# A transformer layer on eight cores: projection groups shifted by a third of a head, output weights in other buffers, two steps of the O-projection issued later

### Which function is being tuned?

```python
def reference(x, w_q, w_k, w_v, w_o, w_gate, w_up, w_down):   # x: 4 x 2048 x 2048, float32
    y = _layernorm(x)
    q, k, v = (y @ w.T split into 16 heads of 128 for w in (w_q, w_k, w_v))
    p = softmax(q @ k^T / sqrt(128))
    x = x + _layernorm((p @ v) @ w_o.T)
    z = _layernorm(x)
    gated = silu(z @ w_gate.T) * (z @ w_up.T)                  # hidden size 8192
    return x + _layernorm(gated @ w_down.T)
```

### What was edited?

- Of a head's six projection groups, the last two (keys 1024 to 2047) move from the head before into the head itself, ahead of the first four groups of the next head. Every step has six fillers. The last head then has two K groups and two O-projection groups of 14 matmuls, 60 fillers in all.
- The fourth quarter of the output weights is loaded in four pieces, three into the buffers of the Q and K weights as they fall dead; the first three gate and up weights get buffers of their own.
- The O-projection's groups 6 and 7 take banks 0 and 1; five instead of six groups are begun ahead of the last head's result.
- The second normalization of a row block is split off as `o_norm` and issued two groups later; the transposes begin at group 10 instead of 8, and ten of them run among the first feed-forward groups. `XN3` has three slots instead of two.

```diff
-    TC1 = at("tc1", LN1T_O + 49152, 1024, BF16)
...
-          at("wo2", VT_O + 32768, 8192, BF16), at("wo3", LN1T_O, 8192, BF16)]
+          at("wo2", VT_O + 32768, 8192, BF16)]
+    WOL = [at("wo12", W_O + 8192, 2048, BF16), at("wo13", W_O, 2048, BF16),
+           at("wo14", LN1T_O + 12288, 2048, BF16), at("wo15", W_O + 4096, 2048, BF16)]
     XR = at("xr", LN1T_O + 16384, 6144, F32)
-    XN3 = at("xn3", LN1T_O + 40960, 4096, BF16)
+    XN3 = at("xn3", LN1T_O + 40960, 6144, BF16)
...
+    WX = [at("wx%d" % i, LN1T_O + 4096 * i, 2048, BF16) for i in range(3)]
...
-        tc = TC0 if h < H - 1 else TC1
-        if r == 0 and h == H - 1:
-            wt("v", w_done[2 * H - 1])
         wt("v", tree_tok[n // 2])
-        part = tadd((tc if r == 0 else TA).r(0, 1024), TA.r(0, 1024), TB.r(0, 1024), vT)
+        part = tadd((TC0 if r == 0 else TA).r(0, 1024), TA.r(0, 1024), TB.r(0, 1024), vT)
         if r == 0:
             return
         wt("v", part)
         if r == 1 and h >= 1:
             wt("v", den_tok[(h - 1, 1)])
-        sum_tok[h] = tadd(RB.r(0, 1024), (tc if r == 1 else RB).r(0, 1024), TA.r(0, 1024), vR)
+        sum_tok[h] = tadd(RB.r(0, 1024), (TC0 if r == 1 else RB).r(0, 1024), TA.r(0, 1024), vR)
...
-    OB = [6, 7, 2, 3, 4, 5]
+    def wo_last(kc, tok):
+        wt("g", tok)
+        wo_in[kc] = dma("g", WOL[kc - 12].r(0, 2048), wo[kc, :, :], dWO[kc - 9])
+
+    def wo_at(kc, j):
+        return WO[kc // 4].r((kc % 4) * 2048 + j * 512, 512) if kc < 12 else WOL[kc - 12].r(j * 512, 512)
+
     o_pe = {}
 
+    def o_bank(n):
+        if n in (6, 7):
+            return n - 6
+        return [6, 7, 2, 3, 4, 5][(n if n < 6 else n - 8) % 6]
+
     def oproj(n, kc):
 
         qc, j = n // 4, n % 4
-        b = OB[n % 6]
+        b = o_bank(n)
         if kc == 0:
             wt("t", bank_free[b])
-        wt("t", wo_in[kc // 4], o_tok[(kc, 0 if qc < 4 else 1)])
+        wt("t", wo_in[kc // 4 if kc < 12 else kc], o_tok[(kc, 0 if qc < 4 else 1)])
         tok = mm(PS.r(b * 512, 512), OT.r(kc * 1024 + qc * 128, 128),
-                 WO[kc // 4].r((kc % 4) * 2048 + j * 512, 512), kc == 0, kc == NKC - 1,
+                 wo_at(kc, j), kc == 0, kc == NKC - 1,
...
-    for gi in range(6):
+    for gi in range(4):
         for _ in proj_group(0, gi):
             pass
-
-    FILL = [6, 5, 5, 6, 5, 5, 8, 8, 6, 5, 5, 6, 5, 5, 8, 8]
+    w_load(3)
+
+    def fill_of(h):
+
+        for hh, gi in ((h, 4), (h, 5), (h + 1, 0), (h + 1, 1), (h + 1, 2), (h + 1, 3)):
+            if hh == H:
+                break
+            yield from proj_group(hh, gi)
+            if gi == 5 and h + 2 < H:
+                w_load(2 * h + 4)
+            if gi == 1 and h + 2 < H:
+                w_load(2 * h + 5)
+            if gi == 5 and h == H - 2:
+                wo_last(12, w_done[2 * h + 1])
+            if gi == 1 and h == H - 2:
+                wo_last(13, w_done[2 * h + 2])
+            if gi == 5 and h == H - 1:
+                wo_last(14, w_done[2 * h + 1])
+                wo_last(15, w_done[2 * h + 1])
+        if h == H - 1:
+            for n in (0, 1):
+                for kc in range(14):
+                    oproj(n, kc)
+                    yield
+
+    FILL = [6, 6, 6, 6, 6, 6, 6, 6, 6, 6, 6, 6, 6, 6, 6, 6]
+    LASTFILL = [4, 4, 4, 4, 4, 4, 4, 4, 3, 4, 3, 4, 3, 4, 3, 4]
     for h in range(H):
-        if h + 2 < H:
-            if h == 0:
-                w_load(3)
-            w_load(2 * h + 4)
-        if h + 1 < H:
-            def fill_of(h=h):
-                for gi in range(6):
-                    for _ in proj_group(h + 1, gi):
-                        yield
-            fills = FILL
-        else:
-            def fill_of():
-                for n in (0, 1):
-                    for kc in range(12):
-                        oproj(n, kc)
-                        yield
-            fills = [2, 2, 2, 2, 2, 1, 1, 0, 1, 1, 1, 1, 2, 2, 2, 2]
-        fill = fill_of()
+        fills = FILL if h < H - 1 else LASTFILL
+        fill = fill_of(h)
         for i in range(16):
             scores(h, i)
             if h >= 1 and i in (3, 6):
-                if h + 1 < H:
-                    denominators(h - 1, 0 if i == 3 else 1, next_bank())
-                else:
-                    denominators(h - 1, 0 if i == 3 else 1, 7)
+                denominators(h - 1, 0 if i == 3 else 1, next_bank())
             for _ in range(fills[i]):
                 next(fill, None)
             if i >= 2:
@@ -505,30 +521,21 @@
                 pv(h - 1, 14 + i)
             if i % 2:
                 tree(h, i)
-            if i == 6 and 1 <= h and h + 2 < H:
-                w_load(2 * h + 5)
-            elif i == 6 and h == 0:
-                w_load(5)
             if i == 1 and h in (4, 8, 12):
                 wo_load(h // 4 - 1, pv_tok[16 * h - 1])
         next(fill, None)
-        if h == H - 2:
-            wo_load(3, w_done[2 * H - 1])
-
-
-    for kc in range(12, 15):
-        oproj(0, kc)
+
+
+    oproj(0, 14)
     pv(H - 1, 14)
-    for kc in range(12, 15):
-        oproj(1, kc)
+    oproj(1, 14)
     pv(H - 1, 15)
     for n in (2, 3):
         for kc in range(15):
             oproj(n, kc)
         denominators(H - 1, n - 2, n - 2)
-    for n in (4, 5):
-        for kc in range(15):
-            oproj(n, kc)
+    for kc in range(15):
+        oproj(4, kc)
...
+    def o_norm(qc):
+        sl = qc % 3
         row_rstd(1, row_aggr(1))
-        if qc >= 2:
-            wt("v", t3_pe[qc - 2])
+        if qc >= 3:
+            wt("v", t3_pe[qc - 3])
         n3_tok[qc] = op("v", lambda e: e.tensor_scalar(
-            XN3.r(p * 2048, 2048), XR.r(sl * 2048, 2048), MV.r(2, 1), SDV.r(3, 1),
+            XN3.r(sl * 2048, 2048), XR.r(sl * 2048, 2048), MV.r(2, 1), SDV.r(3, 1),
             ALU.subtract, ALU.mult), vN3)
         if qc + 3 < NQC:
             xr_load(qc + 3)
...
+    def we_buf(m):
+        return WX[m] if m < 3 else WE[m % 6]
+
     def we_load(m, tok=None):
-        wt("g", tok, we_done.get(m - 6))
+        wt("g", tok, we_done.get(m - 6) if m >= 9 else None)
         src = wg if m % 2 == 0 else wu
...
-    for n in range(6):
+    for n in range(5):
         oproj(n, 15)
         o_stats(n)
         if n == 3:
             o_chain(0)
-    for n in range(6, 4 * NQC):
+    t3_at = [(qc, q) for qc in range(NQC) for q in range(4)]
+    for n in range(5, 4 * NQC):
         qc, j = n // 4, n % 4
-        if qc >= 2:
-            t3(qc - 2, j)
+        if n >= 10:
+            t3(*t3_at.pop(0))
         for kc in range(NKC):
             oproj(n, kc)
         o_stats(n)
+        if j == 1:
+            o_norm(qc - 1)
         if j == 3:
             o_chain(qc)
-    for m in range(3, 6):
+    o_norm(NQC - 1)
+    for m in range(3, 9):
...
-    tq = 0
     for hf in range(2):
         for hc in range(3):
+            if hf == 0 and hc:
+                t3(*t3_at.pop(0))
             gb = eproj(hc, 0, hf, B6)
-            if hf == 0 and hc < 2:
-                t3(6, tq)
-                tq += 1
+            if hf == 0:
+                t3(*t3_at.pop(0))
             ub = eproj(hc, 1, hf, B6)
-            if hf == 0 and hc < 2:
-                t3(6, tq)
-                tq += 1
+            if hf == 0:
+                t3(*t3_at.pop(0))
             gated(hc, hf, gb, ub)
         if hf == 0:
-            for q in range(4):
-                t3(7, q)
-    for m in range(6, 12):
+            while t3_at:
+                t3(*t3_at.pop(0))
+    for m in range(9, 12):
```

More of the change, by code:

```diff
@@ L338, in build_nc @@
     tO = C("tO")
-    dWO = [C("dWO%d" % i) for i in range(4)]
+    dWO = [C("dWO%d" % i) for i in range(7)]
     k_sb, q_sb = {}, {}
@@ L540, in build_nc @@
     sT3 = C("sT3")
-    dWE = [C("dWE%d" % i) for i in range(6)]
+    dWE = [C("dWE%d" % i) for i in range(9)]
     xr_in, x2_st, n3_tok, t3_pe, add_tok = {}, {}, {}, {}, {}
@@ L608, in t3 @@
             kc = 4 * q + i
-            tok = mm(PS.r(b * 512 + i * 128, 128), XN3.r((qc % 2) * 2048 + kc * 128, 128),
+            tok = mm(PS.r(b * 512 + i * 128, 128), XN3.r((qc % 3) * 2048 + kc * 128, 128),
                      IDENT.r(0, 128), True, True, tT3 if i == 3 else None)
@@ L617, in build_nc @@
     we_in, we_done = {}, {}
+    def we_buf(m):
+        return WX[m] if m < 3 else WE[m % 6]
     def we_load(m, tok=None):
-        wt("g", tok, we_done.get(m - 6))
+        wt("g", tok, we_done.get(m - 6) if m >= 9 else None)
         src = wg if m % 2 == 0 else wu
-        we_in[m] = dma("g", WE[m % 6].r(0, 2048), src[m // 2, :, :], dWE[m % 6])
+        we_in[m] = dma("g", we_buf(m).r(0, 2048), src[m // 2, :, :], dWE[m if m < 3 else 3 + m % 6])
     for qc in range(3):
@@ L659, in eproj @@
             last = kc == NKC - 1
-            tok = mm(PS.r(b * 512, 512), WE[m % 6].r(kc * 128, 128),
+            tok = mm(PS.r(b * 512, 512), we_buf(m).r(kc * 128, 128),
                      LN3T.r(kc * 1024 + hf * 512, 512), kc == 0, last, tE if last else None)
```

### Where does the old version spend its time?

The page is one execution under the profiler, slowest core; times in us unless marked ns, Lnnn a source line. Parts: engine busy times, 40 slices in busy tenths (PEclk is TensorE's granted clock), DMA queues, the critical chain, the costliest instruction groups (busy, mean ns, idle before and its releaser), DMA issues.

```text
span 2354.5 us, 26957 instructions; the slowest of 8 cores (2333.1 to 2354.5 us)
## 1 busy us (share of the span) xinstructions
PE 2285.1 (97%) x10656; PEld 1034.9 (44%) x10656; DVE 575.4 (24%) x771; ACT 584.7 (25%) x781; POOL 130.8 (6%) x249
## 2 busy tenths in 40 slices
PE   4999999999999989999999999999999999999997
PEld 2444444444444434444444444444444444444443
DVE  4510034554554565510110110011001100000005
ACT  2421166666666642220000000000000000000003
POOL 1000000000000000000000000000000000000000
PEclk9999999999999988889999999999999999999999
DMA  9530021322323053154444444444444474435473
GB/s 229 156 59 14 9 36 28 63 37 35 56 36 63 10 125 135 72 99 74 79 75 78 76 77 77 76 77 75 79 74 80 73 131 75 77 67 87 75 179 143
DMA packets 43852, 186.34 MB, mean 79 GB/s; under 512 B 4816, under 2 KB 4816, under 8 KB 37584
## 3 DMA queue, kind: packets, MB, share of 16 engines
q0 software_dynamic: 36816, 134.27, 34.5%
q1 hardware_dynamic: 6912, 50.33, 6.1%
HBM read 302.06 MB, written 16.78 MB: 135 GB/s over the span
## 4 chain that ended last, share of the span: by engine, by line
PE 90%; DVE 3%; ACT 2%; DMA 2%; issue 2%; DVEq 0%; POOL 0%; ACTq 0%; SPq 0%; POOLq 0%
PE ps L162 90%; DMA wvs<-wv 1%; DMA xs<-xb 1%; DVE x L789 1%; ACT tt L165 0%; ACT pt L165 0%; ACT qt L168 0%; DVE rec L441 0%; DVE st L557 0%; DVE st L583 0%; ACT x L165 0%; ACT pvc L168 0%; ACT sdv L165 0%; ACT ln3t L168 0%; DVE fs L771 0%
## 5 line engine op out<-in xcount | busy, mean ns | idle before, releaser
L162 PE MATMUL ps<-ln3t,we 128*128 128x512 bf16 x4096 | 893.0, 381 | 0.8 <-ACT ln3t L168 0.8
L162 PEld LDWEIGHTS ps<-ln3t,we 128*128 128x128 bf16 x4096 | 402.4, 98 | 488.8 <-issue 25.8
L162 PE MATMUL ps<-ln1t,w 128*128 128x512 bf16 x1536 | 370.7, 379 | 3.0 <-ACT qt L168 3.0
L165 ACT ACTIVATE pt<-ps,kon 128x1024 bf16<-128x1024 f32 x256 | 284.7, 1114 | 191.8 <-PE ps L162 191.5
L165 ACT ACTIVATE sil<-ps 128x512 f32<-128x512 f32 x128 | 76.4, 597 | 789.5 <-PE ps L162 789.4
L162 PE MATMUL ps<-wvs,ln1t 128*128 128x512 bf16 x1024 | 227.1, 383 | 6.0 <-DMA wvs<-wv 6.0
L162 PEld LDWEIGHTS ps<-ln1t,w 128*128 128x128 bf16 x1536 | 148.2, 98 | 189.5 <-issue 14.7
L162 PE MATMUL ps<-ring,ga 128*128 128x512 bf16 x1024 | 222.1, 379 | 1.4 <-DVE gb L670 1.0
L162 PE MATMUL ps<-ring,gb 128*128 128x512 bf16 x1024 | 221.7, 379 | 0.0
L162 PEld LDWEIGHTS ps<-wvs,ln1t 128*128 128x128 bf16 x1024 | 100.4, 99 | 125.8 <-issue 10.7
L162 PE MATMUL ps<-pt,vt 128*128 128x512 bf16 x512 | 153.7, 382 | 0.7 <-ACT pvc L168 0.7
(11 more groups left out here) (50 smaller groups left out, 853.0 us busy)
## 6 DMA issues: line engine op xcount, KB each, us to landing
we<-wg POOLq DMA_DIRECT2D x64, 512.0 KB, 6.0
we<-wu POOLq DMA_DIRECT2D x64, 512.0 KB, 6.0
ring<-wd POOLq DMA_DIRECT2D x64, 512.0 KB, 6.1
xs<-xb SPq DMA_DIRECT2D x16, 1024.0 KB, 8.9
wvs<-wv POOLq DMA_DIRECT2D x16, 512.0 KB, 15.3
w<-wq POOLq DMA_DIRECT2D x16, 512.0 KB, 5.1
w<-wk POOLq DMA_DIRECT2D x16, 512.0 KB, 5.2
wo<-wo POOLq DMA_DIRECT2D x4, 2048.0 KB, 16.1
```

The costliest lines, as they stand in the source:

```text
L162: return op("t", lambda e: e.matmul(dst, lhsT, rhs, start=start, stop=stop), ctr)
L165: return op("s", lambda e: e.activation(dst, src, fn, bias=bias, scale=scale), ctr)
```

### What were the times without the change?

| | |
|---|---|
| time, median of 3 runs | 2342.87 us (2342.86 to 2342.87) |
| the profiled execution's own time | 2356.09 us |
| span of its slowest core (4) | 2354.5 us, mean granted clock 0.980 |
| spans of the others | 2333.1 (core 6) to 2354.4 us (core 5), clock 0.980 to 0.994 |
| TensorE busy | 2285.1 us, 97% of the span |
| VectorE, ScalarE, GpSimd busy | 575.4, 584.7, 130.8 us |
| share of the chain that ended last | TensorE 90%, VectorE 3%, ScalarE 2%, DMA 2% |

### Faster or slower?

New time over old: 1.0026, so close to no change.

The changed kernel takes 2349.94 us against 2342.87 us (medians of 13 runs each). In some runs of either kernel cores of one die were granted a lower clock, so every comparison here uses undisturbed executions, or dies of one, in which each core's mean clock was 0.9885 or more. Over these the ratio is 1.0026 with an interval of 1.0018 to 1.0035: about 6 us slower, where 7 us faster was forecast.

The account below looks back on a forecast made before the run. The prediction took TensorE to bound the kernel, its matmuls unchanged, so only idle time and clock could move. New stalls of 22 us less savings of about 29 us gave -7 us: 2336 us, range 2326 to 2346.

Parts of the forecast that it names:

- the term of the heads: Heads 1 to 14: a new stall of 1.55 us in each of 14 heads, 22 us, less 2.4 us of Q-copy waits.
- the saving in the O-projection: O-projection and behind: waits of 5.2 us (first normalization chain) and 13.9 us (transposes) and 3.4 us of clock go.
- The stall in a head: Step 5, heads 1 to 14: first Q group waits 1.55 us for the second K group's bank, its copy behind the exponential.
- The small waits for Q copies go with the old pattern: In the heads: TensorE's small waits for copies of Q, 2.4 us in all, were to disappear.
- the whole 5.2 us: O-projection: TensorE's wait for the first normalization chain, 5.2 us, was to be covered by groups 5 to 7.
- 13.9 us of waits at the transposes: Transposes behind the O-projection: their copies no longer queue on ScalarE behind the second square root, saving 13.9 us.
- 3.4 us of clock: Clock dip behind a long wait, 0.66 over 10 us, costs 3.4 us and should go too.
- the O-projection's groups 5 to 7: O-projection: these groups, about 10 us, were to cover the first normalization chain's wait of 5.2 us.
- the 4.0 us forecast: Last head: the fillers last until the reciprocal is done, so TensorE's wait of 4.0 us for it goes.
- The rival that was feared: Heads 1 to 14: each stall also lowers the clock, 3.4 us each, 48 us in all, 2384 us; slower had chance 0.16.
- the forecast's reason against its rival: Against a clock lowered by the heads' stalls: waits of 2.3 us had left core 6's clock at full.

### Why was the prediction wrong?

The main cause of the slowdown is a stall that the change puts into each of 14 heads: the first Q projection group asks for the PSUM bank that the second K group has just filled, while the copy that frees it stands behind an exponential on ScalarE. TensorE loses 1.80 us at it. A head grew from 35.41 to 37.28 us, 26 us in 14 heads. With only the banks of the denominators changed so that the Q group gets the other bank, the kernel took 2321.3 us, 28 us less than the changed kernel (2349.1 us) and 22 us less than before. With the fillers of steps 3 to 6 as 7, 7, 5, 5 instead of 6 each, so that the copy goes ahead of the exponential, and the banks left as they were, it took 2328.2 us.

The prediction named this stall, its place and its releaser, and judged rightly that TensorE can't fill it. It said minus 7 us because two steps failed: the term of the heads was too small (+19 us forecast, +26 measured), and the saving in the O-projection was counted in full, as if the new order had no waits of its own (-22.5 us forecast, -13.4 measured). The measured column takes mean core spans, 2339.2 us before and 2345.2 us after; the last head is what remains:

| stage | forecast, us | measured, us | how measured |
|---|---|---|---|
| heads 1 to 14 | +21.7 - 2.4 = +19.3 | +26.2 | 14 x (37.28 - 35.41) |
| O-projection and behind | -5.2 - 13.9 - 3.4 = -22.5 | -13.4 | 2325.8 - 2339.2, a run with the heads put back as before |
| last head | -4.0 | -6.8 | what remains of +6.0 |
| sum | -7 | +6.0 | 2345.2 - 2339.2 |

- **The stall in a head was sized 1.55 us, and costs 1.80.** The forecast took the copy's end as the restart, and left out that TensorE goes on 0.26 us later. That is 3.5 us over 14 heads.
- **"The small waits for Q copies go with the old pattern" was wrong.** The forecast took 2.4 us off for them. A wait of 0.22 us stands in front of the first denominator of a head after the change too; it is for a K copy now. The same rotation that was followed for the Q group would have shown it.
- **The O-projection's saving was the step with the largest error, 9 us.** The forecast took off the whole 5.2 us that TensorE waited for the first normalization chain, 13.9 us of waits at the transposes and 3.4 us of clock, and looked for no wait in the new order. The transposes' waits went. But groups 6 and 7 now sit in banks 0 and 1, which the first transpose wants, and the last block sits in banks 2 to 5, which the first feed-forward group wants. TensorE waits 3.2 us for the chain at both places and on most cores runs slower behind them, on core 2 16 matmuls in 5.2 to 5.3 instead of 3.6 us, some 1.7 us each time: 2 x (3.2 + 1.7), about 10 us given back. So nothing of the 3.4 us of clock was saved. Core 2 of the changed kernel, by time (start, us, instruction [idle before, releaser]):

```profile
885.64 21.75 PE L164 MATMUL ps<-wo,ot 128*128 128x512 bf16 x100
910.57 0.38 PE L164 MATMUL ps<-ident,xn 128*128 128x128 bf16 x4 [3.19 <-ACT tt L167]
910.79 5.30 PE L164 MATMUL ps<-wo,ot 128*128 128x512 bf16 x16
...
996.53 5.22 PE L164 MATMUL ps<-ln3t,wx 128*128 128x512 bf16 x16 [3.22 <-ACT tt L167]
```

- **That the O-projection's groups 5 to 7, about 10 us of matmuls, cover the first chain was only half right.** The wait for the first chain is gone, but VectorE takes the statistics of groups 6 and 7 after the first chain and its second normalization, so the second chain is late in its turn. The lines below are VectorE of the changed kernel on core 2 (start, us, instruction): TensorE had ended group 7 at about 900.5 us, two groups of 3.46 us ahead of 907.4, where its run of 100 matmuls above ends, and its statistics come 5 us later.

```profile
901.87 1.28 DVE L564 BATCH_NORM_STATS2 st<-ps 128x6 f32<-128x512 f32 x2
...
904.27 1.34 DVE L608 TENSOR_SCALAR xn<-xr,mv,sdv 128x2048 bf16<-128x2048 f32 x1
905.54 1.29 DVE L564 BATCH_NORM_STATS2 st<-ps 128x6 f32<-128x512 f32 x2
```

- **The last head gave back more than the 4.0 us forecast.** The forecast counted only the wait for the reciprocal. On core 2 a wait of 0.65 us went with it, and so did slower matmuls behind it: two took 0.85 us where they take 0.43 at full clock, and the granted clock was 0.66 over 10 us. Core 6 stayed at 1.00 there, so this part differs by core. The run with another bank for the denominators bears the size out: its mean core span is 2318.2 us, 21.0 less than before, of which 13.4 are the O-projection's and 1.0 the heads' (35.34 instead of 35.41 us), which leaves 6.6. Core 2 before the change:

```profile
843.86 0.59 PE L162 MATMUL ps<-wo,ot 128*128 128x512 bf16 x1 [4.01 <-DVE rec L441]
844.24 1.06 PE L162 MATMUL ps<-pt,vt 128*128 128x512 bf16 x2
845.09 1.06 PE L162 MATMUL ps<-qt,kt 128*128 128x512 bf16 x2
```

- **The rival that was feared, a clock lowered by each stall in a head, didn't come.** Between 300 and 855 us core 2 was granted 1.00 throughout, and so were the other seven.

```profile
300.00:855.00 555.00, 528.75 (x2421) 233.36 (x2419) 266.54 (x281) 327.34 (x345) 18.18 (x33) 1.00 0.24 41
```

The second of the two waits of 3.2 us is only partly a matter of banks. With the first feed-forward groups moved to the two banks that come free earlier, a wait appeared at the third transpose instead (2.15 us), and the kernel took 2348.3 us, no clear gain on 2349.1. The cause of the first wait is read from the trace alone; no run took it away. What would hide the last chain wasn't tried.

The Trainium skill, "Perfetto Trace Analysis", section "Matmuls", says that independent matmul groups should rotate through different PSUM banks, so that the evacuation of one overlaps the matmuls of the next. The trace agrees: where the rotation broke, the stall was 1.80 us.

### What carries over to other kernels?

When several users draw buffers from one rotation, write out the order of draws for one whole period after a change of schedule: a user that comes in between (here a denominator) can hand the next group the buffer that was just filled. Where a buffer is freed by an in-order engine, count what is queued ahead of the copy at that moment, not only the copy. And when a wait is struck off the sum, follow the buffers to their next user and see what that user now waits for.

### What did the runs show of the hardware?

- Behind its two waits of 3.2 us core 2 of the changed kernel ran for a while at the lower of TensorE's two clock levels, 1.2 instead of 2.4 GHz: 16 matmuls took 5.30 and 5.22 us instead of 3.62. The length of a wait alone doesn't tell whether this happens. In the same execution core 0 went on at full clock behind the first of them (3.18 us, then 3.62 us for the group), and before the change core 6 stayed at 1.00 behind a wait of 4.0 us. On the other side, a wait of 2.15 us at a transpose before the change was followed by slow matmuls on core 2 (lines below: 16 in 5.19 us, the next 16 in 3.62 again), while core 6 stayed at 1.00 behind its waits of up to 2.3 us at the transposes. So the forecast's reason against its rival, that core 6 kept its clock behind such waits, held for that core only. Behind the 1.63 us in the heads no core fell. The Trainium skill, "TensorE: Matmul & The Clock Gate", Part 1, says that idle time lowers this clock and activity releases it; these rows agree in that the slow matmuls come behind a wait and end while TensorE is busy.

```profile
897.43 0.54 PE L162 MATMUL ps<-ident,xn 128*128 128x128 bf16 x4 [2.15 <-ACT ln3t L168]
897.76 5.19 PE L162 MATMUL ps<-wo,ot 128*128 128x512 bf16 x16
```

- A wait that the profile lists is less than the time lost: 1.63 us listed against 1.80 us by the pace of the matmuls, and a lag of 0.14 us isn't listed at all. With 14 heads that made 22.8 us of listed stall into 27 us of gain.
